# Early inputs beside the convolution, and layer 1 of two groups beside the quantisation of W1

### What is the reference?

```python
# mixer: a causal convolution of products, as a matrix product with the taps
kv  = einsum('bhil,bhjl->bijhl', k, v)          # k = v = ctx, 64 heads of 8 channels
out = irfft(rfft(kv) * rfft(ssm_kernel))[..., :L] + kv * D
out = einsum('bijhl,bhil->bjhl', out, layernorm(x))
x   = x + tanh(g_xattn) * out                   # (8, 512, 1024), float32

# feed-forward network on layernorm(x), 1024 -> 4096 -> 1024
def mx_quant(x):       # blocks of 32 along the contraction axis, one exponent each
    scale = exp2(floor(log2(max|x| of the block)) - 6)
    return clip(round(x / scale), -128, 127) * scale
def mx_linear(x, W, b):
    return bf16_round(mx_quant(x) @ mx_quant(W).T + b)
h = mx_layernorm(bf16_round(inputs), ln_w, ln_b)
h = mx_linear(mx_gelu(mx_linear(h, W1, b1)), W2, b2)
x = x + tanh(g_ffn) * bf16_round(inputs + h)
```

### What does the change do?

Inputs of four tiles (0, 2, 4 and 6) are normalised, weighed and quantised in the mixer's heads, and turned by DMA transposes into the buffers that the network's tile loads use later; the network then takes the tiles in the order 0, 2, 4, 6, 1, 3, 5, 7, 8 and on. W1 comes from the host already transposed, so it is quantised in place of being turned; its inverse scales are spread over the partitions by 32 small matmuls in four heads. The 16 banks of group 0 and of group 1 are interleaved, group 1 eleven banks behind. All later inputs are turned by DMA transposes, too. The square part of kk goes from VectorE to ScalarE, and the stretches of y_ps get other borders. The 32 block maxima and the 16 W2 tiles are spread differently over the heads, and W2 has three buffers.

```diff
-W_BUFS = 4
+W_SLOTS = 4
 GROUP = 2
+EARLY = 2 * GROUP
+LAG = 11
+W_TILES = 16
 X_LOADS = 2
 NORM_SLOTS = 8
-L1_BANKS = 3
+L1_BANKS = 4
...
+    early_heads = 4 * EARLY
+    maxima_heads = list(range(6)) + list(range(7, early_heads + 5, 2))
+    maxima_heads += [early_heads + 5 + 2 * n // 3 for n in range(2 * W_TILES - len(maxima_heads))]
+    maxima_of = [[n for n in range(2 * W_TILES) if maxima_heads[n] == h] for h in range(heads)]
+    scales_head = maxima_heads[-1] + 1
+    spread_heads = [scales_head + 2 + scales_head % 2 + 2 * i for i in range(4)]
+    w2_heads = heads - scales_head - 1
+    ints_of, clip_of, quant_of = [{scales_head + 1 + (3 * j + i) * w2_heads // (3 * W_TILES): j for j in range(W_TILES)}
+                                  for i in range(3)]
+    y_base = -PARTS[0][0] * PAIR % 512
+    edges = [0] + list(range(512 - y_base, row, 512)) + [row]
+    stretches = list(zip(edges[:-1], edges[1:]))[::-1]
...
+            def turn_early(u):
+                sp.wait_ge(x_quant, u + 1)
+                sp.dma_start(first_inputs(arena, u // GROUP)[:, :, u % GROUP * P:(u % GROUP + 1) * P], n_bf[u % 2],
+                             transpose=True).then_inc(e_turned[u % 2], 16)
...
-                if i == 1 and h >= 1:
+                if i == 2 and h >= 1:
...
+            def spread_inverses(r):
+                pe.wait_ge(ident_ready, 2)
+                pe.wait_ge(inv_repeated, r + 1)
+                pe.wait_ge(q_ready, spread_heads[r] // TILE_HEADS + 1)
+                pe.wait_ge(x1_ready, spread_heads[r] // TILE_HEADS - 1)
+                for n in range(LB):
+                    mm = nc.tensor.matmul(turn_ps[:, n, :], inv_rows[:, n * P:(n + 1) * P], ident_bf[:], start=True, stop=True)
+                mm.then_inc(inv_spread, 1)
...
+            def squares(h):
+                act.wait_ge(k_loaded[h % 2], 16 * (h // 2) + 16)
+                if h >= 1:
+                    act.wait_ge(lo_ready, h)
+                    act.wait_ge(hi_ready, h)
+                nc.scalar.activation(kk[:, :, 0:CH], k_ext[h % 2][:, :, 0:CH], ACT.Square).then_inc(squares_ready, 1)
...
+            def keep_inverses(r):
+                if r == 0:
+                    for turned in e_turned:
+                        act.wait_ge(turned, 16 * EARLY // 2)
+                act.wait_ge(inv_spread, r + 1)
+                nc.scalar.copy(inv_T[:, r * L:(r + 1) * L], turn_ps[:].rearrange("p n c -> p (n c)")).then_inc(inv_kept, 1)
...
+            def early_norm(u):
+                act.wait_ge(e_shift1, u + 1)
+                if u >= 2:
+                    act.wait_ge(e_turned[u % 2], 16 * (u // 2))
+                nc.scalar.activation(n_bf[u % 2], x1[0][:], ACT.Identity, bias=shift1[:, u:u + 1],
+                                     scale=rs[:, u:u + 1]).then_inc(e_norm, 1)
...
-                nc.vector.tensor_tensor(view(kk, 0, [(PAIR, LB), (CH, DIAG), (1, CH)]),
-                                        view(k_ps, 0, [(CH, LB), (0, DIAG), (1, CH)]),
-                                        view(k, 0, [(EXT, LB), (B, DIAG), (1, CH)]), ALU.mult)
+                nc.vector.tensor_tensor(view(kk, CH, [(PAIR, LB), (CH, DIAG - 1), (1, CH)]),
+                                        view(k_ps, 0, [(CH, LB), (0, DIAG - 1), (1, CH)]),
+                                        view(k, B, [(EXT, LB), (B, DIAG - 1), (1, CH)]), ALU.mult)
...
+                if h >= 3 and h % 4 == 3 and h // 4 < EARLY:
+                    early_statistics(h // 4)
+                if h >= 5 and h % 4 == 1 and h // 4 - 1 < EARLY:
+                    early_second_statistics(h // 4 - 1)
+                if h >= 6 and h % 4 == 2 and h // 4 - 1 < EARLY:
+                    early_input(h // 4 - 1)
+                if h >= 8 and h % 4 == 0 and h // 4 - 2 < EARLY:
+                    early_quantise(h // 4 - 2)
+                for n in maxima_of[h]:
+                    weight_maxima(n)
...
+    first_banks = []
+    for b in range(banks + LAG):
+        first_banks += [(0, b)] if b < banks else []
+        first_banks += [(1, b - LAG)] if b >= LAG else []
...
+        w1_T = sb("w1_T", [P, W_TILES, L // P, 2 * P], BF16)
...
+                if u < GROUP:
+                    sp.wait_ge(l1_ready, 2 * banks)
                 else:
-                    sp.wait_ge(n_ready, t - GROUP + 1)
-                sp.dma_start(xin[t % X_LOADS], x1_t[t]).then_inc(x1_loaded[t % X_LOADS], 16)
+                    sp.wait_ge(n_ready, u - GROUP + 1)
+                sp.dma_start(xin[u % X_LOADS], x1_t[order(t)]).then_inc(x1_loaded[u % X_LOADS], 16)
...
+            def turn_input(t):
+                s, g = t % GROUP, t // GROUP
+                sp.wait_ge(x_quant, t - EARLY + 1)
+                if g >= 3:
+                    sp.wait_ge(l1_ready, banks * g)
+                sp.dma_start(xq_T[:, :, s * P:(s + 1) * P], hq[s][:], transpose=True).then_inc(input_turned[s], 16)
...
-            def turn_weights(j):
-                pe.wait_ge(quant_ready, j + 1)
-                q = w[j % W_BUFS][:, 0:L].bitcast(BF16).rearrange("p (n c a) -> p a n c", n=L // P, a=2)
-                for b in range(2):
-                    if j >= 2:
-                        pe.wait_ge(kept, 2 * (j - 2) + b + 1)
-                    for n in range(L // P):
-                        mm = nc.tensor.transpose(w_turned_ps[2 * (j % 2) + b][:, n, :], q[:, b, n], ident[:])
-                    mm.then_inc(turned, 1)
...
+            for g, b in first_banks:
+                layer1(g, b)
+            for g in range(1, groups + 1):
+                if 2 <= g < groups:
...
-            def keep_w1(j):
-                for b in range(2):
-                    act.wait_ge(turned, 2 * j + b + 1)
-                    col = (2 * j + b) * P
-                    nc.scalar.copy(w1_T[:, :, col:col + P], w_turned_ps[2 * (j % 2) + b]).then_inc(kept, 1)
-
-            def keep_input(t):
-                s, g = t % GROUP, t // GROUP
-                act.wait_ge(input_turned, t + 1)
-                if g >= 1:
-                    act.wait_ge(l1_ready, banks * g)
-                nc.scalar.copy(xq_T[:, :, s * P:(s + 1) * P], tr_ps[:]).then_inc(input_kept, 1)
...
             def weight_quant(j):
-                q = wq[j % 2].rearrange("p (i k) -> p i k", k=nbw)
-                out = w[j % W_BUFS][:, 0:L].bitcast(BF16).rearrange("p (i k) -> p i k", k=nbw)
-                if j == 0:
-                    dve.wait_ge(w_scales, 1)
+                dve.wait_ge(w_scales, j + 1)
                 dve.wait_ge(ints_ready, j + 1)
-                nc.vector.tensor_tensor(out, q, view(w_scale, j * nbw, [(0, QB), (1, nbw)]), ALU.mult).then_inc(quant_ready, 1)
-
-            nc.vector.tensor_scalar(w_scale.bitcast(U16), w_inv[:, 0:L].bitcast(U16), -1.0, 254.0 * 128,
-                                    ALU.mult, ALU.add).then_inc(w_scales, 1)
-            for t in range(GROUP):
-                first_statistics(t)
+                nc.vector.tensor_tensor(w1_T[:, j], wq[j % 2].rearrange("p (k o) -> p k o", o=2 * P),
+                                        view(w_scale, j % 2 * 2 * P, [(0, L // P), (1, 2 * P)]), ALU.mult).then_inc(quant_ready, 1)
+
             weight_ints(0)
-            for t in range(GROUP):
-                second_statistics(t)
             weight_clip(0)
-            for t in range(GROUP):
-                weigh_input(t)
-                quantise_input(t)
-            weight_quant(0)
-            for j in range(1, n1):
+            for j in range(1, W_TILES):
                 weight_ints(j)
-                if j >= 2:
-                    weight_quant(j - 1)
+                weight_quant(j - 1)
                 weight_clip(j)
-                if j in (6, 7):
-                    first_statistics(j - 4)
-                if j in (11, 12):
-                    second_statistics(j - 9)
-                if j in (9, 13):
-                    peak(0, (j - 9) // 4)
-            weight_quant(n1 - 1)
+                if j in (7, 11):
+                    peak(0, j // 4 - 1)
+            weight_quant(W_TILES - 1)
```

More of the change, by code:

```diff
@@ L113, in mixer_block @@
         w2_scale = w_max[:, 0:L // 2].bitcast(BF16)
+        inv_rows = w_max[:, L:L + L // 2].bitcast(BF16)
+        inv_T = raw_weights(arena, 1).bitcast(BF16)
+        w_raw = [raw_weights(arena, 2), raw_weights(arena, 3)]
+        w2_raw = w_raw + [raw_weights(arena, 0)]
+        w2_int = arena[:, X_LOADS * L:(X_LOADS + 1) * L].bitcast(I16)
+        ident_bf = sb("ident_bf", [P, P], BF16)
+        lnw_b, lnb_b = raw_weights(arena, 0)[:, 0:L], raw_weights(arena, 0)[:, L:2 * L]
+        weighted = raw_weights(arena, 1)[:, 0:L]
+        n_bf = [raw_weights(arena, 1)[:, L + i * L // 2:L + (i + 1) * L // 2].bitcast(BF16) for i in range(2)]
+        nb1 = L // QB
+        amax_x, inv_x, scale_x = (sb(f"{n}_x", [P, nb1], BF16) for n in ("amax", "inv", "scale"))
+        e_stats = sb("e_stats", [P, 2, 6], F32)
+        mv1, mv2 = sb("mean_var1", [P, 2], F32), sb("mean_var2", [P, 2], F32)
```

(112 more changed lines are left out.)

362 lines of the change are left out of this document (208 added, 154 removed).

### Where does the old version spend its time?

How to read it: one execution, slowest core, us unless ns; L and a number is a source line. 1 busy time by engine, 2 the same in 40 slices (tenths; PEclk the granted TensorE clock), 3 DMA queues, 4 the chain that set the end, 5 groups by cost and what they waited for, 6 DMA issues and landing times. The chain is left out here.

```text
span 2042.6 us, 29430 instructions
## 1 busy us (share of the span) xinstructions
PE 1930.0 (94%) x11728; PEld 1489.8 (73%) x11776; DVE 1707.5 (84%) x2060; ACT 771.1 (38%) x1028; POOL 967.7 (47%) x1036
## 2 busy tenths in 40 slices
PE   6999999999999999999826599999999999999998
PEld 5888888888788888888725466677776666667763
DVE  6888888888899989989789979888888888888843
ACT  3233332323233233233126444545544444455540
POOL 3888888888899999999912000000000000000000
PEclk9999999999999999999958799999999999999999
DMA  6555555556355555554437401111111111111111
GB/s 220 188 208 197 188 197 196 195 194 214 126 183 173 181 178 174 189 167 169 162 129 278 161 31 53 42 63 63 63 63 63 42 52 63 63 42 53 42 42 73
DMA packets 65769, 264.40 MB, mean 129 GB/s; under 512 B 7712, under 2 KB 7712, under 8 KB 57440
## 3 DMA queue, kind: packets, MB, share of 16 engines
q1 hardware_dynamic: 65632, 262.52, 36.8%
HBM read 219.96 MB, written 42.53 MB: 129 GB/s over the span
## 5 line engine op out<-in xcount | busy, mean ns | idle before, releaser
L242 PE MATMUL y_ps<-kk_hi,slab 128*128 128x512 f32 (+8 forms) x3072 | 872.8, 367 | 7.3 <-DVE lower L385 4.1
L242 PEld LDWEIGHTS y_ps<-kk_hi,slab 128*128 128x128 f32 x3072 | 559.3, 189 | 104.3 <-DVE lower L385 4.4
L242 PE MATMUL y_ps<-kk_lo,slab 128*128 128x512 f32 (+8 forms) x1536 | 563.1, 367 | 0.0
L713 PE MATMUL l_ps<-f_xq_T,w_T 128*128 128x256 bf16 x4096 | 462.1, 276 | 16.1 <-ACT arena L792 13.4
L713 PEld LDWEIGHTS l_ps<-f_xq_T,w_T 128*128 128x128 bf16 x4096 | 405.0, 99 | 70.4 <-ACT arena L792 13.7
L728 PE MATMUL acc_ps<-w_T,arena 128*128 128x512 bf16 x2000 | 444.1, 379 | 2.5
L728 PEld LDWEIGHTS acc_ps<-w_T,arena 128*128 128x128 bf16 x2048 | 199.2, 98 | 231.8
L1058 POOL TENSOR_TENSOR f_rstd<-f_var_eps,f_neg_half 128x1 f32<-128x1 f32 x32 | 23.5, 735 | 716.4 <-DVE f_var_eps L856 716.4
L242 PEld LDWEIGHTS y_ps<-kk_lo,slab 128*128 128x128 f32 x1536 | 290.5, 189 | 47.8
L792 ACT ACTIVATE arena<-l_ps,f_b 128x256 bf16<-128x256 f32 x512 | 214.7, 473 | 221.3 <-PE l_ps L713 215.6
L507 POOL TENSOR_TENSOR lsum<-lower 128x240 f32<-128x240 f32 (+1 forms) x128 | 252.6, 1974 | 72.0 <-DVE lower L385 72.0
(11 more groups left out here) (108 smaller groups left out, 1904.5 us busy)
## 6 DMA issues: line engine op xcount, KB each, us to landing
slab<-taps_scratch SPq DMA_DIRECT2D x128, 512.0 KB, 4.4
arena<-in_w_m SPq DMA_DIRECT2D x32, 1024.0 KB, 6.7
arena<-x_scratch SPq DMA_DIRECT2D x64, 512.0 KB, 4.3
k_ext<-in_ctx_e SPq DMA_DIRECT2D x64, 384.0 KB, 3.1
arena<-in_w SPq DMA_DIRECT2D x24, 1024.0 KB, 7.6
x_tile<-in_x_t SPq DMA_DIRECT2D x32, 512.0 KB, 5.9
x_scratch<-x SPq DMA_DIRECT2D x32, 512.0 KB, 3.9
out_t<-arena SPq DMA_DIRECT2D x32, 512.0 KB, 2.6
```

What stands on the lines that cost most here:

```text
L242: mm = nc.tensor.matmul(y_ps[:, y_base + begin:y_base + end], slab[s][:, half, d * P:(d + 1) * P], kk_part[s][:, begin - d * PAIR:end - d ...
L713: mm = nc.tensor.matmul(l1_ps[bank % L1_BANKS][:, a, :], w1_T[:, k, col:col + P], xq_T[:, k, :], start=(k == 0), stop=(k == L // P - 1))
```

### What were the times without the change?

| what | value |
|---|---|
| time, median of 3 runs | 2042.77 us (2042.62 to 2043.23) |
| the profiled execution | 2044.45 us, its span 2042.6 us |
| TensorE matmuls busy | 1930.0 us, 94% |
| VectorE busy | 1707.5 us, 84% |
| ScalarE busy | 771.1 us, 38% |
| GpSimd busy | 967.7 us, 47% |
| from 120 to 900 us of the span | TensorE 775.9, VectorE 686.9, ScalarE 238.5, GpSimd 712.5 of 780 us |
| from 1046 to 1150 us | TensorE 63.0, VectorE 101.5, ScalarE 57.6 of 104 us |

### Faster or slower?

Run time went down by 1.7%.

| | before | after |
|---|---|---|
| time, median of 4 runs | 2042.87 us (2042.62 to 2043.23) | 2008.36 us (2004.89 to 2010.45) |
| ratio to before, 95% interval | | 0.9826 (0.9814 to 0.9838) |
| span of the profiled execution | 2042.6 us | 2006.4 us |
| convolution's last transpose ends | 1026.8 us | 1039.7 us |
| first matmul of layer 2 begins | 1190.6 us | 1141.8 us |

"Hidden rows" is the start of VectorE's large operation on a group's hidden rows, once a group: a good mark of the pace. The kernel is 34.5 us faster; the prediction had said 65. The marks say where: the convolution ends 12.9 us later, the way from its end to the first layer 2 is 61.7 us shorter (163.8 before, 102.1 after), from there to group 4 it is 22.4 us longer (175.8, 198.2), and groups 4 to 15 are 9.8 us shorter.

What follows compares the result with a forecast made beforehand. TensorE was taken to bound both stages, with a hole between them. Group 2's layer 1 beginning near 1169 us, plus 825 us to the end, less 16 us of input transposes, gave 1978 us, range 1960 to 2003 us.

Steps and rivals of the forecast that it cites:

- 16 us of input transposes: Network: input transposes, 12.2 us for 20 tiles, leave TensorE, so 13 groups give back 16 us.
- The 103 us: Between the stages: convolution ends near 1030 us, layer 1 of both groups 0 and 1 near 1133 us.
- 5 us for the switch of stages: Between convolution and network: 5 us allowed before VectorE's sixteen W1 tiles, which end near 1110 us.
- 4.4 us for a tile of W1: VectorE's quantisation of W1 after the convolution: 4.2 us a tile, 4.4 with the small scale operation, sixteen tiles.
- From there the same course as before: Network from group 2's layer 1, near 1169 us: 825 us to the end as before, less 16 us.
- The convolution should hardly move: Convolution: same matmul columns, one product in four moved to ScalarE, early preparation filling the freed time; end near 1030 us.
- the wait on old products 3 us later in a head: Convolution heads: the wait on the old products comes 3 us later; no gain in time was stated.
- The forecast way to be slower: Network: turning two tiles by DMA takes 35 us, TensorE waits 7 us in 13 groups; about 2070 us, slower 0.09.
- the forecast 36 us: Group 2's inputs load only after 1133 us; preparing two tiles takes about 36 us, so layer 1 begins near 1169 us.

### Why the prediction missed: right in direction, 30 us too fast

The prediction summed: the convolution ends near 1030 us, both groups' layer 1 103 us later, group 2's layer 1 begins 36 us after that, and 809 us are left, the same course as before (825 us) less 16 us of input transposes: 1978 us. Measured were 2008.4 us. In the profiled execution the terms were 1039.7, 102.1, 32.5 and 832.1 us: 9.7 - 0.9 - 3.5 + 23.1 = 28.4 us too many, and the time lies 2.0 us above the span in which the sum was made.

- **What made the kernel faster was foreseen.** The main cause of the 34.5 us is that the way from the convolution's end to the first layer 2 fell from 163.8 to 102.1 us, against 103 forecast. Of these 61.7 us, 23.1 are won up to VectorE's last tile of W1 (101.0 us before, 77.8 after). TensorE's first layer 1 or weight transpose comes 14.3 us after the convolution, where it was 30.1, because four tiles' inputs are ready, and each W1 tile costs VectorE 4.08 us, with no inputs to prepare beside it. The other 38.5 us are won from there to layer 2 (62.8 us before, 24.3 after): group 1's inputs are ready, too, the waits of 6.3 and 13.4 us are gone from there, and a few of its 16 banks are done. With group 1's banks put behind group 0's, the way to the end of both layers 1 took 5.4 us more, so the interleaving is a small part. Early inputs and weights that come transposed were not run apart; their shares are read from the two traces.
- **The 103 us came out in part by luck.** 5 us for the switch of stages and 4.4 us for a tile of W1 had been forecast. Ahead of the first tile's 4.08 us there were 10.3 us, 3.3 of them a wait for W1's second load, and sixteen tiles took 5.1 us less than forecast: an error of 5.3 us and one of 5.1 us cancelled.
- **"From there the same course as before" is the step that failed.** It assumed TensorE without gaps once group 2's layer 1 had begun, and is 23.1 of the 30.4 us. TensorE had 14.7 us of waits in the next 32 us, and its first 112 matmuls around them took 17.5 us in place of 12.3 at the 110 ns of a warm one: 19.9 us. The kernel before has the like wait ahead of its layer 2 (13.43 us, in group 1), and the sum took it out as if it belonged to the preparation. In both kernels ScalarE stands ahead of the biases at a norm whose statistics VectorE takes only after the hidden rows of the group before. In a run with the norms moved out of the way, the wait came back in the next group (11.7 us), and the seven kernels with the change took 198 to 200 us from the first layer 2 to VectorE's work on the hidden rows of group 4, where before took 175.8. Of the 61.7 us won ahead of layer 2, 22.4 were given back here. That the wait moves on is shown; that VectorE's backlog is what keeps the length is argued, and no run tested it.
- **The transposes were mis-sized.** 12.2 us for 20 tiles are 1.22 us a group; the pace of the groups fell from 56.47 to 55.57 us, so 11 groups gave 9.8 us and 13 would give 11.6, not 16. With these 4.4 us the failed term is whole but for 1.3 us the other way, a reading of the trace before: before, group 2's layer 1 began at 1218.86 us and not at 1217, since the 208 matmuls took 25.0 us and not 23.
- **"The convolution should hardly move" failed, too.** 3 us were allowed, and it took 12.9. Two causes are shown: with VectorE's early preparation cut to 64 columns the kernel took 2002.1 us, with a quarter of the raw-weight bytes 1999.2, with both 1993.5. The early work fills more than the time that the squares freed: VectorE was busy for 48.3 of 50 us at 200 us. And three weight maxima in two heads with two buffers leave a load of 1 MB less than a head; these loads landed in 6.3 us (median of 26), and VectorE waited 19.8 us for them. That term was not in the sum.
- **What kept the convolution from getting much worse** was named, but given no size: the wait on old products 3 us later in a head. With the old borders of the stretches and the old place of the wait the kernel took 2031.9 us, 23.5 more, and TensorE waited 25.2 us for those products.
- **The forecast way to be slower did not come.** A DMA transpose of a tile lands in 3.2 us. It shows once: group 2's layer 1 began 3.2 us after VectorE had its second tile ready (1171.1 us), inside a wait of 4.7 us that lies within the forecast 36 us; after group 2 TensorE waits for none. The Trainium skill, in "DMA: Bandwidth & Descriptors" under "DMA Transpose (X-bar)", confines it to two-byte types; all tiles turned here are bf16, and no run here tried another.

What is not closed: with both cuts the convolution ends 2.8 us before that of the kernel before, which had lost 7.1 us to a stall at its weight scales; some 4 us of new costs thus stay. One wait of 3.0 us is left, at 609 us in the changed kernel: TensorE's transpose back of the mixed rows starts there at 611.88 us, when ScalarE's copy of the spread inverse scales has just ended (610.78 + 0.99). The tile around it took 34.6 us in place of 30.9 with both cuts, too, and the next three, each with one set of the small matmuls for the inverse scales, 31.4 us. This was read from the traces and not removed in a run.

### What carries over to other kernels?

A wait in the trace before is not won because its neighbour is removed: ask which engine is behind, and whether the backlog will move to the next group. Filling a free engine beside a bound stage pays only if its lateness is borne: the later wait on its results, put back with the old borders (23.5 us here), and the late loads (9.2 us) each weighed more than the 5.4 us of interleaving. And look at the terms of a sum that came out right: two of them may cancel. Where a stage ends at a different time in each run, compare stretches from its end and not totals.

### What did the runs show of the hardware?

- A wait of 4.14 us cost 7.1. In the kernel before, VectorE's weight scales made TensorE wait 4.14 us at 535 us; the granted clock then stood at 0.50, the 1.2 GHz level, until about 545 us, and the tile took 38.0 us in place of 30.9. The windows of before, 3 us each:

```profile
536.00:539.00 3.00, 0.00 (x0) 0.00 (x0) 3.00 (x4) 0.00 (x0) 1.08 (x2) 0.90 0.00 0
539.00:542.00 3.00, 2.79 (x7) 2.21 (x8) 3.00 (x4) 0.23 (x1) 2.77 (x3) 0.50 0.00 0
542.00:545.00 3.00, 3.00 (x9) 2.32 (x8) 0.82 (x1) 2.42 (x2) 2.88 (x4) 0.50 0.70 227
545.00:548.00 3.00, 3.00 (x17) 2.61 (x16) 1.55 (x3) 0.00 (x0) 0.87 (x1) 0.96 0.78 253
```

  After the changed kernel's wait of 3.0 us at 609 us the clock was 0.59 and 0.55 in the next two windows of 2 us; its waits of up to 1.7 us between 60 and 560 us left it at 1.00. The Trainium skill, "TensorE: Matmul & The Clock Gate", Part 1, says that half rate is the state at rest and that activity releases it; the rows agree, with 0.50 behind the wait (9 matmuls in 3 us) and 0.96 once TensorE had been at work from 539.21 to 545 us (17 matmuls in 3 us).
- Two programs with the same convolution differed by 5.2 us in its end (1035.5 and 1040.7 us), and the changed kernel's times spread over 5.6 us, where the kernel before stayed within 0.6 in its first four runs and within 3.0 and 2.4 in two later sets of seven. With the small weight loads alone the spread is 0.8 us, but with both cuts, which have the same small loads, it is 3.7. What varies is thus not shown.
- A DMA transpose of 128 x 1024 bf16 took 3.2 us to land beside the network's light traffic and 5.6 us beside the convolution's: medians of 28 and of 4.
